# First stage of a two-layer network on one core: three engines' lists re-ordered, the output product cut in two, diagonal products a step sooner

### What is the reference?

```python
def step(state, qkvg):                       # one token of the gated linear attention
    qt, kt, vt, gt = qkvg
    state = gt[:, :, None] * state + kt[:, :, None] * vt[:, None, :]
    out = jnp.einsum('bs,bst->bt', qt, state)
    return (state, out)
...
y = x + out @ Wo + bo                        # here x is already normalized
return (y - mu) * jax.lax.rsqrt(var + EPS) * gamma + beta
...
x = x + _L0_attn_ref(_layernorm(x), ...)     # the stage of the change
x = x + _L0_ffn_ref(_layernorm(x), ...)      # its routing is part of the same stage
```

### What was edited?

TensorE's, VectorE's and ScalarE's lists get a new order. `output` is split: `output_base` (bias and identity product) stands a level earlier than the main product. `attended` moves from the second place of a step to the end of the step before (lag 2 instead of 3). The level-0 products go to bank 1 instead of bank 6, and `diagonal` moves from the head of VectorE's list to the end of the step before (lag 1 instead of 2). ScalarE does `norm` right after `router_in0`, `post_norm` before `queries_keys`, and `named` before `gate`.

```diff
--- before.py
+++ after.py
@@ -783,8 +783,8 @@
                                           scale=ids[:, bass.ds(g * GT + t, 1)])
                 last.then_inc(s_name, 1)
 
-            steps(act, [(attended, 3), (router_in0, 4), (logits0, 4), (norm_in, 1), (queries_keys, 1), (post_norm, 3), (state_values, 1),
-                        (gate, 1), (norm_again, 2), (norm, 0), (named, 4), (assembled, 2), (cross, 2), (router_norm, 3)])
+            steps(act, [(attended, 3), (router_in0, 4), (norm, 0), (logits0, 4), (norm_in, 1), (post_norm, 3), (queries_keys, 1),
+                        (state_values, 1), (named, 4), (gate, 1), (assembled, 2), (cross, 2), (norm_again, 2), (router_norm, 3)])
 
             def gelus(pair, par):
                 act.wait_ge(s_hT, pair + 1)
@@ -1018,7 +1018,7 @@
                 dve.tensor_tensor(q, q, gg, ALU.mult).then_inc(s_upd, 1)
                 if after(g, 1):
                     dve.wait_ge(s_ins, g)
-                dve.tensor_tensor(AS[:].rearrange("p (t n) -> p t n", t=GT), bank[6][:, 0:GT * HB].rearrange("p (t n) -> p t n", t=GT),
+                dve.tensor_tensor(AS[:].rearrange("p (t n) -> p t n", t=GT), bank[1][:, 0:GT * HB].rearrange("p (t n) -> p t n", t=GT),
                                   diag_m[:].unsqueeze(1).broadcast_to([P, GT, HB]), ALU.mult).then_inc(s_aev, 1)
 
             def level(grp, lo, hi):
@@ -1129,8 +1129,8 @@
             def lev(n):
                 return lambda grp: level(grp, n, n + 1), 2
 
-            steps(dve, [(diagonal, 2), (norm_stats, 0), lev(1), (tabulate, 5), (post_a, 3), lev(2), (choose, 4), lev(3), (count_chosen, 4), lev(4),
-                        (post_b, 3), lev(5), (post_stats, 3), lev(6), lev(7), (place, 4)])
+            steps(dve, [lev(1), (tabulate, 5), (norm_stats, 0), lev(2), lev(3), (post_a, 3), lev(4), (choose, 4), lev(5), (count_chosen, 4),
+                        lev(6), (post_b, 3), lev(7), (post_stats, 3), (place, 4), (diagonal, 1)])
 
             dve.wait_ge(s_tadd, NG)
             dve.tensor_scalar(sid[:], table[:], float(NTOK // 2), None, ALU.add).then_inc(s_sid, 1)
@@ -1550,7 +1550,7 @@
                 g = grp.g
                 pe.wait_ge(s_xnT, g + 1)
                 if after(g, 1):
-                    pe.wait_ge(s_ge, g)
+                    pe.wait_ge(s_aev, (g - 1) * NL + 1)
                 pe.matmul(bank[1][:], wq_sb[:], xnT[:], start=True, stop=True).then_inc(s_q, 1)
                 pe.matmul(bank[0][:], wk_sb[:], xnT[:], start=True, stop=True).then_inc(s_k, 1)
 
@@ -1574,8 +1574,6 @@
                 for lv in range(lo, hi):
                     if lv == 0:
                         pe.wait_ge(s_ge, g + 1)
-                        if after(g, 1):
-                            pe.wait_ge(s_aev, g * NL)
                     else:
                         pe.wait_ge(s_upd, g * NLP + lv)
                     if 2 <= lv < NL:
@@ -1590,7 +1588,8 @@
                         for t in range(GT):
                             for h in range(2):
                                 mine = slice(t * P + h * HB, t * P + (h + 1) * HB)
-                                last = pe.matmul(bank[6 - lv % 2][h * HB:(h + 1) * HB, t * HB:(t + 1) * HB], K[:, p, mine], Q[:, p, mine], start=True, stop=True)
+                                last = pe.matmul(bank[6 - lv % 2 if lv else 1][h * HB:(h + 1) * HB, t * HB:(t + 1) * HB], K[:, p, mine], Q[:, p, mine],
+                                                 start=True, stop=True)
                     last.then_inc(s_lev, 1)
 
             def insert(grp):
@@ -1624,10 +1623,12 @@
                     last = pe.matmul(o1, v1, AD[:, p, (2 * b + 1) * P:(2 * b + 2) * P], start=False, stop=True)
                 last.then_inc(s_av, 1)
 
-            def output(grp):
+            def output_base(grp):
                 bias(bank[4][:], bo_r, GT, P)
                 pe.wait_ge(s_xb, grp.g + 1)
                 pe.matmul(bank[4][:], ident, xb[:].rearrange("p t d -> p (t d)"), start=False, stop=False, skip_group_check=True)
+
+            def output(grp):
                 pe.wait_ge(s_ot, grp.g + 1)
                 for t in range(GT):
                     last = pe.matmul(bank[4][:, t * P:(t + 1) * P], OT[:, t * P:(t + 1) * P], wo_sb[:], start=False, stop=True,
@@ -1681,9 +1682,9 @@
             def lev(lo, hi):
                 return lambda grp: level(grp, lo, hi), 2
 
-            steps(pe, [lev(1, 2), (attended, 3), (tabulate, 5), (router_in0, 4), (output, 3), lev(2, 3), (logits0, 4), (norm_in, 1), lev(3, 4),
-                       (queries_keys, 1), lev(4, 5), (earlier0, 4), (state_values, 1), lev(5, 6), (gate, 1), lev(6, 7),
-                       lev(7, 8), (insert, 2), (lambda grp: level(grp, 0, 1), 1), (cross, 2)], leave=2)
+            steps(pe, [lev(1, 2), (tabulate, 5), (router_in0, 4), lev(2, 3), (output_base, 3), lev(3, 4), (output, 3), (logits0, 4),
+                       lev(4, 5), (norm_in, 1), lev(5, 6), (queries_keys, 1), lev(6, 7), (state_values, 1), (earlier0, 4), (gate, 1),
+                       lev(7, 8), (insert, 2), (lambda grp: level(grp, 0, 1), 1), (cross, 2), (attended, 2)], leave=2)
             last_but_one, last = Group(NG // 2 - 1, 0, 0), Group(NG // 2 - 1, 1, 0)
             router_in0(last)
             tabulate(last_but_one)
```

### What did one profiled run look like?

One profiled execution on the slowest core, in us unless ns is written; L12 is line 12 of the kernel. 1 busy time (PEld: TensorE's weight loads), 2 busy tenths in 40 slices (PEclk: granted clock), 3 DMA queues, 4 the chain that ended last, 5 costly groups with the idle time before them and its releaser, 6 DMA issues.

```text
span 1067.9 us, 20433 instructions
## 1 busy us (share of the span) xinstructions
PE 794.1 (74%) x6269; PEld 541.9 (51%) x6270; DVE 609.1 (57%) x2074; ACT 408.9 (38%) x986; POOL 377.5 (35%) x484
## 2 busy tenths in 40 slices
PE   3877777539887046897878778887989877789890
PEld 2555555425444014665656556665767654455450
DVE  4577677636554433674664546655857545544445
ACT  3465554421112021553452434433544442333344
POOL 2255534233220677004322253322031224554441
PEclk9999999659999556998896879968999899999995
DMA  9996000009994147474434344442636111222217
GB/s 202 321 406 252 11 11 11 11 23 273 343 341 131 55 138 163 126 237 147 140 126 112 96 118 134 135 122 80 177 107 170 43 34 53 61 68 59 60 49 236
DMA packets 118348, 143.67 MB, mean 135 GB/s; under 512 B 11218, under 2 KB 75864, under 8 KB 118006
## 3 DMA queue, kind: packets, MB, share of 16 engines
q1 hardware_dynamic: 108662, 125.17, 39.5%
q0 software_dynamic: 8448, 16.86, 5.2%
q10 hardware_dynamic: 1152, 0.52, 0.2%
HBM read 72.42 MB, written 44.89 MB: 110 GB/s over the span
## 4 chain that ended last, share of the span: by engine, by line
PE 47%; DVE 23%; issue 15%; ACT 5%; another core or an unknown queue 5%; DMA 2%; POOL 1%; DVEq 0%; ACTq 0%; POOLq 0%; SPq 0%
PE banks L1802 5%; PE banks L1941 4%; DVE sb_mx L1280 4%; PE bank L1722 4%; PE banks L1804 3%; PE bank L1843 2%; PE bank L1828 2%; PE bank L1955 2%; DVE sb_hT L1150 2%; DVE sb_st L962 2%; ACT sb_gT L791 2%; PE bank L1830 2%; PE bank L1829 2%; PE bank L1593 1%
## 5 line engine op out<-in xcount | busy, mean ns | idle before, releaser
L1280 DVE TENSOR_REDUCE sb_mx<-banks 128x3 f32<-128x384 f32 x256 | 139.2, 555 | 155.2 <-PE banks L1804 91.9
L853 ACT ACTIVATE sb_PT<-bank 128x384 f32<-128x384 f32 x256 | 123.1, 489 | 174.2 <-PE bank L1830 127.2
L1802 PE MATMUL banks<-sb_S 120*128 120x256 f32 x512 | 136.4, 352 | 25.2 <-DVE sb_mx L1280 9.6
L1828 PE MATMUL bank<-sb_S 122*128 122x256 f32 x256 | 110.6, 432 | 12.8 <-issue 10.1
L631 POOL DMA_INDIRECT sb_R<-slots_out,sb_gidx x96 | 100.8, 1050 | 34.0 <-issue 28.6
L1802 PEld LDWEIGHTS banks<-sb_S 120*128 120x128 f32 x512 | 88.5, 216 | 42.4 <-issue 17.8
L648 POOL DMA_INDIRECT rows_in<-sb_xg,sb_srow x64 | 63.0, 984 | 102.6 <-DVEq L1373 77.3
L669 POOL DMA_INDIRECT rows_out<-sb_yd,sb_dest x72 | 69.9, 971 | 78.3 <-issue 41.5
L1941 PE MATMUL banks<-sb_w1d,sb_xdT 128*128 x144 | 80.6, 643 | 4.7 <-ACT sb_xdT L891 3.3
L1804 PE MATMUL banks<-sb_maskq,sb_identb 128*128 128x256 bf16 x256 | 78.9, 308 | 0.0
L1830 PE MATMUL bank<-sb_maskk,sb_identb 128*128 128x256 bf16 x256 | 77.6, 303 | 0.0
(11 more groups left out here) (308 smaller groups left out, 1726.4 us busy)
## 6 DMA issues: line engine op xcount, KB each, us to landing
sb_S<-sb_RR SPq DMA_DIRECT2D x64, 384.0 KB
rows_in<-sb_zrow SPq DMA_DIRECT2D x8, 2080.0 KB, 24.1
sb_w1r<-w SPq DMA_DIRECT2D x32, 512.0 KB
sb_w2r<-w SPq DMA_DIRECT2D x32, 512.0 KB
sb_S<-parts SPq DMA_DIRECT2D x128, 96.0 KB
parts<-sb_qkh SPq DMA_DIRECT2D x32, 256.0 KB
sb_xd<-rows_in SPq DMA_DIRECT2D x72, 65.0 KB
parts<-sb_qkl SPq DMA_DIRECT2D x16, 256.0 KB
```

Of the source, the lines that this page charges most:

```text
L853: act.activation(PT[:, i % 2, n, :], bank[4 + n % 2][:, P:512], ACT.Exp, scale=SCORE_SCALE).then_inc(s_exp, 1)
L1280: dve.tensor_reduce(m[:, n // GB, n % GB], bank[n % GB][:].rearrange("p (c n) -> p c n", c=4)[:, 1:4, :], AX.X, ALU.max).then_inc(s_maxr, 1)
L1802: pe.matmul(bank[b][:, c * 2 * P:(c + 1) * 2 * P], SQ[0:KM, 2 * r + h, n0:n0 + P], keys, start=(c == 0), stop=False, skip_group_check=True)
L1828: pe.matmul(bk[:, 0:2 * P], k1, q, start=True, stop=False, skip_group_check=True)
```

### How long did it take before?

| what | value |
|---|---|
| median of 3 executions | 1082.94 us (1075.55 to 1097.43) |
| the profiled execution | 1069.71 us, span 1067.9 us |
| PE / DVE / ACT / POOL busy over the span | 74% / 57% / 38% / 35% |
| first stage: first and last diagonal multiply of VectorE start at | 22.2 us and 174.3 us |
| chain that ended last, whole span | PE 47%, DVE 23%, issue 15% |

### What was expected?

No engine is full; the TensorE-VectorE relay sets the first stage's 23.2 us step. Removing a 3.19 us wait, less charges, nets about 2.2 us over about six steps, some 13 us: 1069 us, range 1051 to 1085.

### Faster or slower?

Slower: a run takes 1.0% more time than it did.

Over 26 executions each, the kernel takes 1092.89 us after the change (1076.08 to 1103.9) and 1082.95 us before it (1068.47 to 1104.65): a ratio of 1.0104, 95% interval 1.007 to 1.0138. The ratio is taken from the faster executions of both kernels, here and in the experiments, and so is not the quotient of the medians. By it the change costs about 11 us. The profiled execution of after took 1089.65 us.

The account below looks back on a forecast made before the run.

Parts of the forecast that it names:

- the sum: First stage: net about 2.2 us a step over about six full steps, some 13 us or 1.2% faster.
- six steps: First stage, pipeline of eight groups: about six steps are full, each gaining about 2.2 us net.
- the first steps and the drain gain little: Both ends of the first stage's pipeline: little gain there, no size given; the sum counts only the full steps.
- strongest risk: ScalarE's normalization, ahead of the logits copy, waits for statistics: a step loses the 2.2 us and 2 more, about 1097 us.
- The relay between TensorE and VectorE: First-stage middle step of 23.2 us: set by levels passed between the two engines and what stands between levels.
- The wait of VectorE for the output product: First-stage step, at 110.17: the 3.19 us wait goes; less charges of 0.4 and 0.5 us, net about 2.2 us.

### Why was the prediction wrong?

The forecast was about 1.2% faster, and the kernel became 1.0% slower, because one term of the sum was given as nothing and another was multiplied by six steps of which most did not run at the clock it was taken from.

**The main cause of the slowdown: the start.** The prediction said that "the first steps and the drain gain little". The drain did: 56.2 us against 56.3 us. The start lost 9.5 us. ScalarE takes its list in order, and with `norm`, the normalization of the next group, ahead of `norm_in`, the copy of the transposed x of the group before, the first group's work waits until the second group's x has been loaded and its statistics are done: ScalarE stands idle for 8.59 us, and the first diagonal multiply starts at 31.7 us instead of 22.2 us. With the second group's normalization put back behind the first group's work, all else as changed, the kernel took 1084.45 us, ratio to the kernel before 0.9952 (0.9882 to 1.0022) instead of 1.0104: the slowdown was gone, but no gain is clear of the noise. The same normalization moved in the kernel before, and nothing else, delayed the end of the stage by 8.8 us. The prediction did name this move as its strongest risk, but looked for the harm at the copy of the logits in the full steps; that its price for it, a time of 1097 us, lies near the measured one is luck. In the full step that ran at full clock ScalarE did wait there for the statistics, 2.85 us at 150.05, and the logits were copied at 151.60, right behind the normalization and just as TensorE's product for them was done (its last rows start at 150.40 and end about 151.5): this step lost nothing to it.

**The relay between TensorE and VectorE: right in kind, a little short in size.** The wait of VectorE for the output product was to vanish, for 2.2 us a step net. At full clock a step fell from 23.21 to 21.61 us, 1.6 us. VectorE's waits of one step before, besides 3.19 us for the output product at 110.17:

```profile
106.80 0.19 DVE L1127 TENSOR_TENSOR sb_table<-sb_table,bank 128x32 f32<-128x32 f32 x1 [0.16 <-PE bank L1677]
...
119.54 0.42 DVE L1036 TENSOR_TENSOR sb_Q<-sb_Q,sb_T 128x256 f32<-128x256 f32 x1 [0.34 <-PE bank L1593]
...
123.22 0.29 DVE L1044 TENSOR_TENSOR sb_Q<-sb_Q,sb_T 128x128 f32<-128x128 f32 x1 [0.56 <-PE banks L1587]
```

With the 3.19 us they make 4.25 us. VectorE's waits in the full-clock step after:

```profile
144.63 0.44 DVE L1036 TENSOR_TENSOR sb_Q<-sb_Q,sb_G 128x256 f32<-128x256 f32 x1 [0.45 <-PE bank L1591]
...
147.23 0.42 DVE L1036 TENSOR_TENSOR sb_Q<-sb_Q,sb_T 128x256 f32<-128x256 f32 x1 [0.20 <-PE bank L1591]
...
149.22 0.42 DVE L1036 TENSOR_TENSOR sb_Q<-sb_Q,sb_T 128x256 f32<-128x256 f32 x1 [0.88 <-PE bank L1591]
...
150.41 0.89 DVE L962 BATCH_NORM_STATS2 sb_st<-bank 128x6 f32<-128x128 f32 x4 [0.22 <-PE bank L1634]
...
152.17 0.43 DVE L1036 TENSOR_TENSOR sb_Q<-sb_Q,sb_T 128x256 f32<-128x256 f32 x1 [0.34 <-PE bank L1591]
```

They make 2.09 us, of which the output product has 0.22. The waits fell by 2.16 us, as forecast, and VectorE's busy time rose by 0.53 us (18.66 against 18.13), which was not forecast. Most of that is the diagonal multiply, 1.10 us instead of 0.73 us: at its new place it meets GpSimd's first gate product (rows in the last section).

**Why the forecast gain did not come: six steps were counted at full clock.** Between the first and the last diagonal multiply the changed kernel took 157.3 us, 5.2 us more than before. Of its last four steps one ran at full clock, in 21.61 us; the others took 24.17, 28.06 and 24.67 us at a mean granted clock of 0.86, 0.70 and 0.86. In the kernel before, three of these four ran at full clock. In the step of 28.06 us the clock fell here (a stretch of TensorE's timeline):

```profile
115.83 0.69 PE L1591 MATMUL bank<-sb_Q,sb_K 128*64 128x64 f32 x16 [1.85 <-DVE sb_Q L1018]
116.35 0.66 PE L1678 MATMUL bank<-sb_ohid,sb_oa 128*64 128x32 f16 x24
117.88 1.09 PE L1646 MATMUL bank<-sb_cst,sb_xf 128*128 128x128 f32 x4 [0.86 <-DVE sb_table L1127]
118.89 1.12 PE L1591 MATMUL bank<-sb_Q,sb_K 128*64 128x64 f32 x16
119.95 0.60 PE L1537 MATMUL bank<-sb_b3h,sb_ones 3*128 3x512 bf16 x1
120.48 2.08 PE L1629 MATMUL bank<-sb_xb,sb_cst 128*128 128x512 f32 x2
```

and the granted clock around it, by stretches:

```profile
115.00:116.00 1.00, 0.17 (x5) 0.17 (x6) 1.00 (x2) 1.00 (x4) 0.92 (x2) 1.00 0.03 8
116.00:117.00 1.00, 1.00 (x40) 0.90 (x38) 0.55 (x3) 0.28 (x1) 0.77 (x4) 0.78 0.23 72
...
118.00:133.00 15.00, 15.00 (x95) 10.33 (x96) 8.12 (x41) 4.62 (x11) 4.84 (x9) 0.50 0.00 1
```

The clock goes to 0.50 after a gap of 1.85 us and some small products, and stays there for some 17 us, while TensorE is busy without a pause from 118 to 133 us: the identity product takes 2.08 us instead of 1.12, and the step 28.06 us. With products that nothing reads added in the two gaps (1.85 and 0.86 us), nothing else different, the clock stayed at 1.00 in all four steps, which took 21.6 to 21.9 us, and the kernel 1081.53 us, ratio 0.9997 (0.996 to 1.0034) instead of 1.0104. With the second group's normalization put back as well it took 1070.21 us, 0.9906 (0.9868 to 0.9943). That is near the 1069 us of the prediction, but it needed two things that the change does not have. The count of six was too high besides: in that kernel, whose steps also hold the added products, only the last four of seven steps were shorter than before (21.6 to 21.9 us), and in its trace the stage ended 7.7 us sooner than before (222.9 against 230.6 us), where the sum had 13. The Trainium skill, "TensorE: Matmul & The Clock Gate" (Part 1: The HAM clock gate), states that the clock has two levels, 1.2 and 2.4 GHz; the traces agree, with a granted clock of 0.50 from 118 to 133 us and of 1.00 in the steps without a fall.

What sets the moment of a fall stays open. In the three slow steps of after, the gap ahead of level 1 was 1.85 us, in the one at full clock 1.58 us. But the kernel before had a gap of 2.53 us there and kept its clock in that step; it lost it one step later after a gap of 2.54 us, for a step of 24.62 us. Which of the two added groups of products keeps the clock up was not tried apart.

### What carries over to other kernels?

In a software pipeline an order that is good for the full steps has to be read once more for the first step, with the load times beside it: a part of the next group put ahead of the present group's cost nothing in a full step at full clock and 9.5 us at the start. And a step time taken from a trace holds for the granted clock beside it: with another order of its products TensorE lost its clock in three of four steps instead of one, and its work behind a fall took nearly twice as long (2.08 instead of 1.12 us for the identity product).

### What was not expected of the hardware?

Added work made a kernel faster: fillers of about 2 us of TensorE's time a step (19.57 against 17.64 us busy) kept the clock at 1.00, and steps that had taken 24.2 to 28.1 us took 21.9 us and less.

VectorE and GpSimd slowed each other. The multiply of Q with the gate (two inputs in SBUF) took 0.73 us before and 1.10 us after; GpSimd's first gate product took 0.61 us before and 1.34 us after, where it begins beside the last instruction of VectorE's `place`, which also has two inputs in SBUF:

```profile
163.48 0.96 DVE L1111 TENSOR_TENSOR sb_oa<-sb_iota_b,sb_pos 128x768 f16<-128x768 bf16 x1
164.35 1.10 DVE L1018 TENSOR_TENSOR sb_Q<-sb_Q,sb_G 128x512 f32<-128x512 f32 x1
```

GpSimd in the same stretch:

```profile
163.57 1.34 POOL L579 TENSOR_TENSOR sb_T<-sb_G 128x256 f32<-128x256 f32 x1
```

The three end one after the other: GpSimd's at 164.91 us, about 0.5 us after VectorE's first, and VectorE's multiply at 165.45 us, about 0.5 us after that. In the same trace the multiply at 66.34 us, with no gate product beside it, took 0.66 us. The Trainium skill, "SBUF — State Buffer" (SBUF: two separate sides), says that a VectorE instruction with two inputs in SBUF and a GpSimd instruction that reads SBUF take a pair of ports in turn, whole instruction by whole instruction; the order of these ends agrees, but the two later ones follow sooner than each takes alone (0.61 and 0.73 us), so that no part of them overlaps is not shown.
